# Weights of the last mixture's down product loaded a stage earlier, into memory that the attention output gives up tile by tile

## The chip, the cores and the metric

The kernel runs on one core of a Trainium2 chip. The metric is the device time of one execution in microseconds (us); lower is better. Engine names are those of the profile: PE is the tensor engine's matmul, PEld its weight load, DVE the vector engine, ACT the scalar engine, POOL the GpSimd engine, SP the engine that issues most transfers (DMAs). SPq is SP's queue, PEq that of PE.

## What is computed

Four residual layers over x of 4 batches of 512 tokens, 256 wide. Each adds the output of two blocks in a row: an attention or a mixture of experts, and a feed-forward part or another mixture. Only the last layer (3) is touched in its work:

```python
# layer 3, attention: 16 heads of 64
out = jnp.einsum('bhij,bjd->bhid', attn, v)
out = out.transpose(0, 2, 1, 3).reshape(b, n, HEADS * DIM_HEAD)
return ln(out @ Wout, g_out)                       # [4, 512, 256]
...
# layer 3, mixture: E, K, D, H = (8, 2, 256, 512)
scores = jax.nn.softmax(x @ gate_w.T, axis=-1)
top_scores, sel = jax.lax.top_k(scores, K)         # two experts for each token
...                                                # tokens sorted by expert, x_sorted
h = silu(ragged_dot(x_sorted, w1, gs)) * ragged_dot(x_sorted, w3, gs)
y = ragged_dot(h, w2, gs)                          # w2: [8, 512, 256], the down weights
out = zeros.at[tok_sorted].add(y * scores_sorted[:, None])
...
x = x + mixture(attention(x))
```

## The kernel before

All data are float32. A stage is a block of the program: the five engines run their own instruction streams in it, tied by semaphores, and meet at its end. The order inside each engine is written out by hand. The last layer goes through these stages.

**Attention.** Its result, 16 heads by 64 for all 2048 tokens, stands in `c.out_t` (the same memory as the queries `c.qt`; named `mem_qt` in the profile), 64 KB in each of the 128 partitions: 8 pairs of heads by 2048 tokens.

**Output stage** (`attention_output`). PE multiplies `c.out_t` by the output weights tile by tile (128 tokens each, `project`, L1296 and L1302), in five parts of 4, 4, 4, 2 and 2 tiles (`TAPERED`). After a part's last matmul it raises `y_ready` by one. DVE and ACT normalise the part. The next mixture's router works one part behind: it picks two experts for each token, and POOL writes each token's row twice, by indirect DMAs (L1676), into a table in HBM sorted by expert (`sorted_f`). The second copy of a row comes from a buffer of two halves that ACT fills (`scalar_double`, L1702), so the filling for part 2 waits for the writes of part 0. SP issues the loads of the mixture's gate and up weights at the stage's start (`sync`, L1632, `tw_f_wab`, two of 4 MB), and behind them, in `sync_last`, waits until all rows are written (L1636) and the table of tiles stands (L1638), and loads the first tile of sorted rows.

**Tile stage** (`experts_by_tile`, called for `f3`). 39 tiles of 128 sorted rows, each of one expert. PE runs, for tile t: the gate and up products `ab` (L2223, 32 matmuls), the turn of the next tile's rows `x` (L2205, 2 matmuls), and the down product `y` of the tile before (L2243, 8 matmuls in the profile, `last_product`). POOL (L2178) and DVE (L2302) copy each half of the expert's gate and up weights for a tile two ahead. ACT takes `y` out (L2282) and POOL writes it to HBM by an indirect DMA (L2193). SP's stream of the stage begins with the loads of tiles 1 and 2 (`load_rows`, L2090 and L2091), then issues the load of the down weights, one DMA of 4 MB (L2151, `twd_f_wd`), and then loads a tile whenever one has been used. The first `y` waits for that DMA:

```python
if t == 0:
    pe.wait_ge(tw.wd_loaded, 16)
```

**End.** When all tiles are stored, SP loads the result rows into `com_f_rows` (8 DMAs of 512 KB, L2368) and DVE adds them, weighted, to x (L2378); SP stores x.

Memory is given by stacks from the left and the right; what a stage opens is freed at its end. `c.out_t` is freed with the output stage.

Of the kernel before, what the change touches and what calls it, by code (L numbers as in the profile page):

```python
# [18 lines left out]
ds = bass.ds  # L19

P = 128
B, S, D = 4, 512, 256
T = B * S
# [1123 lines left out]
def attention_output(nc, c, l, ow, later, stack, block, next_part, inputs):  # L1147
# [21 lines left out]
    pn_ready, pn_copied, y_ready, centred, h_ready, link_s = (m.sem(x) for x in ("pn_ready", "pn_copied", "y_ready", "centred", "h_ready", "link"))  # L1169
    mv_ready, rooting, rstd_ready = m.sem("mv_ready"), m.sem("rooting"), m.sem("rstd_ready")  # L1170
    part = next_part(stack, two_banks[:, 1, :], h_ready, ow)
    iw = inputs() if inputs is not None else None

    @block.sync
# [177 lines left out]
class TernaryLinear:  # L1352
# [18 lines left out]
    def sync_last(self, sp):  # L1371
        pass
# [130 lines left out]
    return c  # L1503


def output_memory(nc, stack, c, l):
    m = Memory(nc, stack, f"mem{l}", side="right")
    c.p_null = m.sb("p_null", [P, B, QT, H])
    c.qt = m.sb("qt", [P, HP, T])
    c.out_t = c.qt  # L1510


def attention_memory(nc, stack, c, l):
# [67 lines left out]
class Router:  # L1581
# [6 lines left out]
    def __init__(self, nc, c, mx, src_rows, ready, rw, sorted_rows, r, ahead, stack, x_ps, l_ps, r_ps, xt_of, copy_rows, number, cleared, one_bank, first_rows, parts=EVEN):  # L1588
        m = Memory(nc, stack, f"route_{mx.name}", side="right")
        top = mx.top  # L1590
        self.L, self.begin, self.width = len(parts), [f for f, _ in parts], [n for _, n in parts]
        self.end = [f + n for f, n in parts]
        self.nc, self.c, self.mx, self.ready, self.rw, self.sorted_rows, self.r = nc, c, mx, ready, rw, sorted_rows, r
        self.src_rows, self.src, self.xt_of, self.copy_rows, self.number, self.cleared = src_rows, src_rows[:, :, 0:D], xt_of, copy_rows, number, cleared
        self.ahead, self.wr, self.wr_rows, self.loaded = ahead, rw.wr, rw.wr_rows, rw.loaded
        self.one_bank, self.first_rows = one_bank, first_rows
        self.copies = copy_rows.shape[1] // QT if copy_rows is not None else 0
        self.x_ps, self.l_ps, self.r_ps = x_ps, l_ps, r_ps
        self.lg, self.ex = m.sb("lg", [P, QT, E]), m.sb("ex", [P, NT, E])
        self.largest = m.sb("largest", [P, QT])  # L1600
        self.hot = m.sb("hot", [P, top, NT, E])
        self.tmp, self.red = m.sb("tmp", [P, QT, E]), m.sb("red", [P, QT])
        self.chosen, self.earlier = m.sb("chosen", [P, E]), m.sb("earlier", [P, self.L, E])
        self.sel, self.sel_b = m.sb("sel", [P, NT + 1, E], BF16), m.sb("sel_b", [P, self.L, E], BF16)
        self.desc_i, self.desc = m.sb("desc_i", [P, E], I32), m.sb("desc", [P, E])
        self.base_i, self.base = m.sb("base_i", [P, E], I32), m.sb("base", [P, E])
        self.slot, self.over = m.sb("slot", [P, QT, E]), m.sb("over", [P, QT, E])
        self.picked, self.pos_f = m.sb("picked", [P, top, QT, E]), m.sb("pos_f", [P, top, NT])
        self.parts, self.total, self.kept = m.sb("parts", [P, top, NT, E]), m.sb("total", [P, NT]), m.sb("kept", [P, top, NT])
        if not mx.cap:  # L1610
            self.edge_i, self.edge = m.sb("edge_i", [P, NT], I32), m.sb("edge", [P, NT])
# [10 lines left out]
        self.n_iotas = 2 if mx.cap else 5  # L1622
        self.linked = 0

    def link(self, dve, ins):
# [6 lines left out]
            sp.dma_start(dst, weight).then_inc(semaphore, 16)  # L1632

    def sync_last(self, sp):
        for (semaphore, value), n in zip(self.scattered, self.width):
            sp.wait_ge(semaphore, value + 16 * n * self.mx.top)  # L1636
        if not self.mx.cap:
            sp.wait_ge(self.tabled, 2)  # L1638
        self.first_rows(sp)
# [433 lines left out]
class TileWeights:  # L2073


    def __init__(self, nc, stack, mx, weights, sorted_rows, r, first_tile=None):
# [10 lines left out]
        self.weight_d = weights[2]  # L2087
# [9 lines left out]
    def second(self, nc, stack, mx):  # L2097
        m = Memory(nc, stack, f"twd_{mx.name}")
        self.xs += [m.sb(f"xs{n}", [P, W]) for n in range(self.early, self.G)]
        self.wd = m.sb("wd", [P, E * mx.hidden // P, D])  # L2100
        self.load_d = (self.wd[:], self.weight_d.rearrange("e (k p) f -> p (e k) f", p=P), self.wd_loaded)


def experts_by_tile(nc, c, mx, tw, expert_rows, r, com, ahead=(), soon=(), rel=None):
# [15 lines left out]
    with ExitStack() as stack:  # L2120
# [78 lines left out]
        def _(pe):  # L2199
# [33 lines left out]
            def last_product(t, expert):  # L2233
                if small:
                    pe.wait_ge(ht_copied, t + 1)
                else:
                    pe.wait_ge(hid_ready, t + 1)
                if t == 0:
                    pe.wait_ge(tw.wd_loaded, 16)
                if t >= 2:  # L2240
                    pe.wait_ge(y_copied, t - 1)
                for f in range(FC):
                    last = nc.tensor.matmul(y_ps[t % 2][:], hid_t[t % 2][:, f, :] if small else hid[t % 2][:, P * f:P * (f + 1)], tw.wd[:].rearrange("p (e k) f -> p k e f", k=FC)[:, f, ds(expert, 1), :].rearrange("p a f -> p (a f)"),  # L2243
                                            start=(f == 0), stop=(f == FC - 1))
                last.then_inc(y_ready, 1)

# [97 lines left out]
class Combine:  # L2344
# [1 line left out]

    def __init__(self, nc, c, mx, expert_rows, r, start, dst, stack, side=None, spare=None, soon=B, given=None):
# [4 lines left out]
        rows = [m.sb(f"rows{b}", [P, own, QT, D]) if own else given(b).unsqueeze(1) for b in range(B)]  # L2354
# [309 lines left out]
def build(nc, d, out):  # L2664
# [15 lines left out]
    with ExitStack() as stack:  # L2680
# [19 lines left out]
        def attend(l, iw, iw_stack, bias_of, causal, w_out, next_part, later=(), combine=None, relative=None, ternary=None, inputs=None):  # L2700

            with ExitStack() as outer:
                output_memory(nc, outer, c, l)
# [13 lines left out]
        def cleared(l):  # L2717
            return (c.rows_cleared[l], 16 * 3 * CLEARS)

        def route_output(mx, w_router, r, ahead, waits):  # L2720

            def next_part(stack, bank, h_ready, ow):
                m = Memory(nc, stack, f"turn_{mx.name}", side="right")
                both = m.ps("both", [P, 2 * QT + 1, E])
                rw = RouterWeights(nc, stack, mx, w_router, side="right")
                loads, first_rows = ahead()
                return Router(nc, c, mx, c.h_rows, (h_ready, 1), rw, sorted_rows[mx.name], r, rw.loads + loads, stack, [bank, m.ps("x_ps", [P, S])[:]],
                              both[:, 0:QT, :], both[:, QT:, :], lambda b: c.two_xt[:, b % 2, :, :], c.copy_rows, True, waits, True, first_rows, TAPERED)
            return next_part

        def route_sum(mx, src_rows, ready, rw, r, first_rows, stack):
# [79 lines left out]
        with ExitStack() as inner:  # L2811
# [7 lines left out]
            attend(3, iw, in_stacks[3], band_bias(bands[3]), False, d["L3_cond_Wout"], route_output(f3, ffn["gate_w"], r_f3, f3_weights, []), combine=com)  # L2819
            kept3[0].second(nc, inner, f3)  # L2820
            com = Combine(nc, c, f3, done["f3"], r_f3, c.x, c.x, inner, soon=2)
            experts_by_tile(nc, c, f3, kept3[0], done["f3"], r_f3, com, soon=[kept3[0].load_d])
            with stage(nc) as (stack, block):
                out_stored = Memory(nc, stack, "end").sem("out_stored")

# [33 lines left out]
```

## Time and profile before

| | |
|---|---|
| time, median of 3 runs | 2193.96 us (2191.88, 2193.96, 2194.10) |
| profiled execution: its own time | 2190.84 us |
| its span, first to last instruction | 2189.1 us |
| mean granted clock of TensorE | 0.95 |
| PE busy | 1980.1 us (90% of the span) |
| DVE, ACT, POOL busy | 1120.9, 963.9, 603.0 us |

Times in the profile count from the span's start. The output stage of layer 3 runs from 1825.9 to about 1934 us, the tile stage from about 1936 to 2166, the end to 2189. The three runs lie within 0.1% of each other; the profiled execution is 3.1 us below their median, so differences are worked out inside the one execution and then carried to the median.

### The profile page before, as it was taken

How to read it: one execution, taken by the hardware profiler on the slowest of the kernel's cores; microseconds unless marked ns; L12 is line 12 of the kernel's file. 1: busy time of each engine (PE TensorE's matmuls, PEld its weight loads, DVE VectorE, ACT ScalarE, POOL GpSimd, SP SyncE). 2: the span in 40 equal slices, each digit the busy share in tenths (PEclk: the TensorE clock that was granted, in tenths of full speed). 3: DMA queues.
4: the chain of work that ended last, by engine and by line, in shares of the span. 5: the costliest groups of instructions: out<-in, count | busy, mean ns of one | idle time of the engine just before them, and what ended most of it. 6: DMA issues, size and time to landing. Idle time of an engine off the chain costs nothing. (4 is left out here: it accounts for less than half of the span.)

```text
span 2189.1 us, 46642 instructions
## 1 busy us (share of the span) xinstructions
PE 1980.1 (90%) x16922; PEld 1486.5 (68%) x16922; DVE 1120.9 (51%) x3351; ACT 963.9 (44%) x2533; POOL 603.0 (28%) x911
## 2 busy tenths in 40 slices
PE   6899999988999999699988976988899999959995
PEld 3477777744777777466655655874567777759994
DVE  5388882275888824101115554108578883333333
ACT  2388882155888822111112331214588883211110
POOL 2022210066111104311115343116711111433332
PEclk9999999999999999799998986999989999979997
DMA  3185523000644221333222553631010004131114
GB/s 112 36 253 150 146 82 101 1 10 19 177 110 118 60 78 38 108 112 108 98 87 76 174 172 124 208 110 49 1 43 22 22 12 155 47 123 49 48 46 132
DMA packets 158562, 197.93 MB, mean 90 GB/s; under 512 B 15443, under 2 KB 132142, under 8 KB 158348
## 3 DMA queue, kind: packets, MB, share of 16 engines
q1 hardware_dynamic: 146732, 168.83, 25.3%
q0 software_dynamic: 11616, 26.26, 3.4%
q8 instruction: 132, 2.16, 0.4%
q14 instruction: 82, 0.67, 0.1%
HBM read 120.33 MB, written 88.64 MB: 95 GB/s over the span
## 5 line engine op out<-in xcount | busy, mean ns | idle before, releaser
L1034 ACT ACTIVATE att_pr<-all_h,att_nmax 128x512 f32<-128x512 f32 (+3 forms) x768 | 420.0, 550 | 14.8 <-DVE att_nmax L986 14.8
L1100 PEld LDWEIGHTS att_t_ps<-all_ident,att_pr 64*128 64x128 f32 x3840 | 152.8, 139 | 60.8 <-DVE att_pt L997 27.7
L1296 PE MATMUL out_y_ps<-outw_wo,mem_qt 128*128 128x256 f32 x768 | 180.5, 389 | 0.0
L2002 PE MATMUL exp_f_h_ps<-exp_f_xs_t,cw_f_w 128*128 128x512 f32 (+1 forms) x512 | 173.7, 499 | 1.5 <-DVE exp_f_xs_t L2040 1.5
L2014 PE MATMUL exp_f_y_ps<-cw_f_w,exp_f_hid 128*128 128x256 f32 x768 | 168.4, 379 | 0.0
L1100 PE MATMUL att_t_ps<-all_ident,att_pr 64*128 64x64 f32 x3840 | 163.4, 224 | 1.2 <-DVE att_pt L997 0.5
L1296 PEld LDWEIGHTS out_y_ps<-outw_wo,mem_qt 128*128 128x128 f32 x768 | 145.8, 195 | 25.4 <-issue 6.2
L2014 PEld LDWEIGHTS exp_f_y_ps<-cw_f_w,exp_f_hid 128*128 128x128 f32 x768 | 144.8, 190 | 19.5 <-issue 0.5
L2070 ACT ACTIVATE exp_f_hid<-exp_f_h_ps 128x512 f32<-128x512 f32 (+1 forms) x128 | 62.5, 491 | 216.9 <-PE exp_f_h_ps L2002 216.9
L949 POOL COPY att_rexp<-att_rinv 128x512 f32<-128x512 f32 x96 | 58.6, 611 | 354.1 <-DVE att_rinv L1001 280.1
L2223 PEld LDWEIGHTS til_f_ab_ps<-til_f_xs_t,til_f_now 128*128 128x128 f32 x1248 | 148.2, 195 | 5.5 <-DVE til_f_xs_t L2290 3.4
L2223 PE MATMUL til_f_ab_ps<-til_f_xs_t,til_f_now 128*128 128x128 f32 x1248 | 148.5, 278 | 2.8 <-POOL til_f_now L2178 2.3
L1048 ACT ACTIVATE att_pt<-att_t_ps 128x1024 f32<-128x1024 f32 x120 | 122.9, 1024 | 57.7 <-PE att_t_ps L1100 57.7
L2002 PEld LDWEIGHTS exp_f_h_ps<-exp_f_xs_t,cw_f_w 128*128 128x128 f32 x512 | 100.1, 196 | 69.3 <-issue 61.1
L997 DVE COPY att_pt<-att_t_ps 128x1024 f32<-128x1024 f32 x120 | 146.4, 1220 | 0.0
L1034 ACT ACTIVATION_READ_ACCUMULATOR att_pr<-all_h,att_nmax 128x1 f32 x768 | 145.5, 189 | 0.0
L1981 POOL DMA_INDIRECT expert_f<-exp_f_ys,exp_f_idx x48 | 46.7, 973 | 307.8 <-DVE exp_f_ys L2049 254.4
L113 POOL TENSOR_TENSOR in_qn<-in_qn,all_minus_half 128x16 f32<-128x16 f32 x32 | 114.6, 3582 | 31.1 <-DVE in_qn L547 30.9
L748 PE MATMUL in_q_ps<-inw_wq,all_xt 128*128 128x512 f32 x256 | 115.9, 597 | 0.6 <-ACT all_xt L645 0.6
L2049 DVE COPY exp_f_ys<-exp_f_y_ps 128x512 f32<-128x512 f32 x24 | 16.6, 692 | 162.3 <-PE exp_f_y_ps L2014 162.3
L2040 DVE COPY exp_f_xs_t<-exp_f_x_ps 128x512 f32<-128x512 f32 (+1 forms) x32 | 16.5, 554 | 162.2 <-PE exp_f_x_ps L1993 162.2
L2290 DVE COPY til_f_xs_t<-til_f_x_ps 128x256 f32<-128x256 f32 x39 | 16.6, 425 | 144.5 <-PE til_f_x_ps L2205 144.5
(402 smaller groups left out, 3915.9 us busy)
## 6 DMA issues: line engine op xcount, KB each, us to landing
sorted_c<-all_zero SPq DMA_DIRECT2D x8, 2056.0 KB, 13.1
sorted_f<-all_zero SPq DMA_DIRECT2D x8, 2056.0 KB, 12.0
cw_f_w<-in_L_ffn_w_dram SPq DMA_DIRECT2D x16, 1024.0 KB, 8.6
cw_f_w<-in_L_ffn_W_dram SPq DMA_DIRECT2D x12, 1024.0 KB, 8.3
band<-rev SPq DMA_DIRECT2D x2, 4096.0 KB, 18.6
tw_f_wab<-in_L_ffn_w_dram SPq DMA_DIRECT2D x2, 4096.0 KB, 20.1
com_f_rows<-expert_f SPq DMA_DIRECT2D x12, 512.0 KB, 6.7
tw_c_xs<-sorted_c SPq DMA_DIRECT2D x39, 128.5 KB
```

The lines of the kernel that those rows point to most:

```text
L113: pool.tensor_tensor(value, value, c.minus_half[0:value.shape[0], 0:1].to_broadcast(list(value.shape)), ALU.pow).then_inc(ready, 1)
L748: last = nc.tensor.matmul(q_ps[t % 2][:, n, :], c.xt[:, k, P * t:P * (t + 1)], wq[:, k, S * n:S * (n + 1)], start=(k == 0), stop=(k == KD ...
L949: pool.tensor_copy(rexp[:], group_ap(rinv, G).unsqueeze(3).to_broadcast([P, B, 2, DH])).then_inc(rexp_ready, 1)
L997: nc.vector.tensor_copy(*pt_and_turned(u)).then_inc(t_copied[e % 2], 1)
L1034: nc.scalar.activation(pr[u % 4][:, hh, at], sc[u % 4][:, hh, at], ACT.Exp, scale=-1.0, bias=nmax[:, b, q, h:h + 1], accum_out=rsum[:, b, ...
L1048: nc.scalar.activation(*pt_and_turned(u), ACT.Copy).then_inc(t_copied[e % 2], 1)
L1100: last = nc.tensor.transpose(t_ps[e % 2][:, half, WIDE * hh + kb, :], pr[u % 4][d, hh, P * kb:P * (kb + 1)], c.ident[d, d])
L1296: nc.tensor.matmul(y_ps[b % 2][:, q, :], c.out_t[:, p, P * at:P * (at + 1)], wo[:, p, :], start=(p == 0), stop=False)
L2002: last = nc.tensor.matmul(h_ps[f % 4][:, 0:cap], w1_sb[n][:, k, P * f:P * (f + 1)], xs_t[n][:, k, :], start=(k == 0), stop=(k == KD - 1))
L2014: last = nc.tensor.matmul(y_ps[(YT * n + t // 2) % 2][:, t % 2, :], hid[n][:, f, P * t:P * (t + 1)], w2_sb[n][:, f, :], start=(f == 0), st ...
L2070: nc.scalar.activation(hid[n][:, f, :], h_ps[f % 4][:, 0:cap], func).then_inc(hid_ready, 1)
L2223: last = nc.tensor.matmul(ab_ps[t % 2][:, n, P * f:P * (f + 1)], now[t % 2][:, k, n, P * f:P * (f + 1)], xs_t[t % (AHEAD + 1)][:, k, :], s ...
```

## The change

The down weights' load leaves the tile stage. The new `Router.sync_last` waits on SP until `y_ready` is 2, which is when PE has read the first 8 of 16 tiles of `c.out_t`, and then issues eight DMAs of 512 KB, one for each expert, into that half: pair of heads number e, tokens 0 to 1023, takes expert e's weights. The other half (tokens 1024 to 2047) later takes the result rows, in place of `com_f_rows`. To keep the memory, `c.qt` is opened before `p_null` and, in layer 3, on the stack of the whole layer. In the other attentions the two only swap places. PE's wait asks for eight DMAs' worth of the semaphore.

```diff
 def attention_output(...)
     part = next_part(stack, two_banks[:, 1, :], h_ready, ow)
+    part.projected = y_ready
...
-def output_memory(nc, stack, c, l):
-    m = Memory(nc, stack, f"mem{l}", side="right")
-    c.p_null = m.sb("p_null", [P, B, QT, H])
-    c.qt = m.sb("qt", [P, HP, T])
+def output_memory(nc, stack, c, l, longer):
+    c.qt = Memory(nc, longer, f"mem{l}q", side="right").sb("qt", [P, HP, T])
     c.out_t = c.qt
+    c.p_null = Memory(nc, stack, f"mem{l}", side="right").sb("p_null", [P, B, QT, H])
...
     def sync_last(self, sp):                       # Router
+        if self.down is not None:
+            sp.wait_ge(self.projected, 2)
+            for dst, weight, semaphore in self.down:
+                sp.dma_start(dst, weight).then_inc(semaphore, 16)
         for (semaphore, value), n in zip(self.scattered, self.width):
             sp.wait_ge(semaphore, value + 16 * n * self.mx.top)
...
     def second(self, nc, stack, mx):               # TileWeights
-        self.wd = m.sb("wd", [P, E * mx.hidden // P, D])
-        self.load_d = (self.wd[:], self.weight_d.rearrange("e (k p) f -> p (e k) f", p=P), self.wd_loaded)
+        if not self.by_expert:
+            self.wd = m.sb("wd", [P, E, mx.hidden // P, D])
...
+    def place_down(self, by_expert):
+        self.by_expert = True
+        self.wd = by_expert
+        self.loads_d = [(self.wd[:, e, :, :], self.weight_d[e].rearrange("(k p) f -> p k f", p=P), self.wd_loaded) for e in range(E)]
...
                 if t == 0:
-                    pe.wait_ge(tw.wd_loaded, 16)
+                    pe.wait_ge(tw.wd_loaded, 16 * E if tw.by_expert else 16)
...
+            def f3_down():
+                kept3[0].place_down(c.out_t[:, :, 0:T // 2].rearrange("p e (k f) -> p e k f", f=D))
+                return kept3[0].loads_d
+
+            def result_rows(b):
+                return c.out_t[:, 2 * b:2 * b + 2, T // 2:T].rearrange("p k (t d) -> p k t d", d=D)
...
-            com = Combine(nc, c, f3, done["f3"], r_f3, c.x, c.x, inner, soon=2)
-            experts_by_tile(nc, c, f3, kept3[0], done["f3"], r_f3, com, soon=[kept3[0].load_d])
+            com = Combine(nc, c, f3, done["f3"], r_f3, c.x, c.x, inner, soon=2, pairs=result_rows)
+            experts_by_tile(nc, c, f3, kept3[0], done["f3"], r_f3, com)
```

On SP, before, from the loads of the gate and up weights to the load of tile 3 (`TENSOR_LOAD` and `ISA` read a tile's number and work out its address; the branches are the stage's border; `all_zero` and `twd_f_xs` are the three buffers of sorted rows):

```order
L1632 DMA tw_f_wab<-in_L_ffn_w_dram 128x16x512 x2
L2090 TENSOR_LOAD r_f_tile
L2090 ISA x2
L2091 ISA
L2091 DMA all_zero<-sorted_f 128x257
...
L2146 UNCONDITIONAL_BRANCH
...
L2091 DMA twd_f_xs<-sorted_f 128x257
L2151 DMA twd_f_wd<-in_L_ffn_w_dram 128x32x256
L2090 TENSOR_LOAD r_f_tile
```

And with the change, the same stretch (`mem3q_qt` is `c.out_t`):

```order
L1633 DMA tw_f_wab<-in_L_ffn_w_dram 128x16x512 x2
L1639 DMA mem3q_qt<-in_L_ffn_w_dram 128x4x256 x8
L2095 TENSOR_LOAD r_f_tile
L2095 ISA x2
L2096 ISA
L2096 DMA all_zero<-sorted_f 128x257
...
L2158 UNCONDITIONAL_BRANCH
...
L2096 DMA twd_f_xs<-sorted_f 128x257
L2095 TENSOR_LOAD r_f_tile
```

The 4 MB load has left the place behind the rows of tile 2, and eight loads stand behind the gate and up weights, a stage earlier and ahead of SP's wait for the written rows. Every other instruction of SP stands where it stood.

On PE, with the change, the first tiles of the tile stage:

```order
L2217 MATMUL til_f_x_ps<-all_ident,all_zero 128x128 x2
...
L2235 MATMUL til_f_ab_ps<-til_f_xs_t,til_f_now 128x128 x16
L2217 MATMUL til_f_x_ps<-all_ident,twd_f_xs 128x128 x2
...
L2235 MATMUL til_f_ab_ps<-til_f_xs_t,til_f_now 128x128 x16
L2217 MATMUL til_f_x_ps<-all_ident,twd_f_xs 128x128 x2
L2255 ISA
L2255 MATMUL til_f_y_ps<-mem3q_qt,til_f_hid 128x256
```

PE's stream is the same but for the operand of the down product, which was `twd_f_wd`; the first `y` still stands behind two `ab` and three `x`. POOL, ACT and DVE have the same instructions in the same order as before, DVE with the result rows' new place.

## Rows read from the trace of the kernel before

**Rows 1.** The chain that ended last, in order of time: start, us, what.

```profile
1938.41 15.00 DMA twd_f_wd<-in_L_ffn_w_dram
...
1953.66 3.25 PE til_f_y_ps L2243 x8
1956.90 3.98 PE til_f_ab_ps L2223 x32
1960.89 0.22 PE til_f_x_ps L2205 x2
1961.11 1.73 PE til_f_y_ps L2243 x8
1962.83 3.57 PE til_f_ab_ps L2223 x32
```

**Rows 2.** Timeline, start of the tile stage: start, us, engine, line, what, idle before.

```profile
1945.52 1.04 POOL L2178 COPY til_f_now<-tw_f_wab 128x1024 f32 x1 [4.86 <-PE til_f_ab_ps L2223]
...
1946.02 0.69 DVE L2330 TENSOR_TENSOR til_f_hid<-til_f_hid,til_f_ab_ps 128x512 f32<-128x512 f32 x1
...
1949.76 0.38 PE L2205 MATMUL til_f_x_ps<-all_ident,twd_f_xs 128*128 128x128 f32 x2
...
1950.18 0.42 DVE L2290 COPY til_f_xs_t<-til_f_x_ps 128x256 f32<-128x256 f32 x1 [2.71 <-PE til_f_x_ps L2205]
...
1951.44 0.33 SPq L2091 DMA_DIRECT2D all_zero<-sorted_f  x1
...
1953.66 3.25 PE L2243 MATMUL til_f_y_ps<-twd_f_wd,til_f_hid 128*128 x8 [3.51 <-DMA twd_f_wd<-in_L_ffn_w_dram]
```

**Rows 3.** Windows: busy of PE, PEld, DVE, ACT, POOL, granted clock, DMA share, GB/s.

```profile
1953.50:1954.00 0.50, 0.34 (x2) 0.33 (x3) 0.00 (x0) 0.00 (x0) 0.00 (x0) 1.00 0.00 0
...
1954.50:1955.00 0.50, 0.50 (x3) 0.35 (x2) 0.00 (x0) 0.00 (x0) 0.00 (x0) 0.50 0.00 0
...
1957.50:1958.00 0.50, 0.50 (x6) 0.50 (x5) 0.00 (x0) 0.00 (x0) 0.00 (x0) 0.86 0.00 0
```

**Rows 4.** Issue to landing, tile loads at the tile stage's start (L2091).

```profile
DMA to landing us min/median/max: 2.1/2.2/2.3
```

**Rows 5.** Timeline of the output stage, PE.

```profile
1841.32 3.72 PE L1296 MATMUL out_y_ps<-outw_wo,mem_qt 128*128 128x256 f32 x16
...
1854.56 3.72 PE L1296 MATMUL out_y_ps<-outw_wo,mem_qt 128*128 128x256 f32 x16
...
1869.73 0.69 PE L1302 MATMUL out_y_ps<-out_null_w,out_pn_t 16*128 16x256 f32 x2
```

**Rows 6.** Windows of the output stage, columns as in rows 3.

```profile
1840.00:1845.00 5.00, 5.00 (x23) 3.62 (x21) 0.00 (x0) 0.00 (x0) 0.00 (x0) 1.00 1.04 387
...
1870.00:1875.00 5.00, 5.00 (x25) 3.64 (x25) 4.17 (x16) 1.23 (x4) 1.27 (x2) 1.00 0.00 0
1875.00:1886.00 11.00, 11.00 (x61) 8.95 (x61) 0.00 (x0) 2.60 (x6) 7.95 (x8) 1.00 0.24 85
```

**Rows 7.** The result rows' eight loads (L2368): ns, first and last start; landing.

```profile
L2368 SPq DMA_DIRECT2D com_f_rows<-expert_f x8: 359/504/1360, 2166.4 to 2172.4; - x8
...
DMA to landing us min/median/max: 4.1/6.8/8.6
```

**Rows 8.** Waits on SP's queue, 1870 to 1936 us: total, times, longest.

```profile
SPq L1636 <- DMA sorted_f<-all_xt,r_f_pos: 101.1, 2, 96.8
```

**Rows 9.** Timeline of the output stage, ACT.

```profile
1898.61 1.06 ACT L1702 ACTIVATE all_xt<-all_h 128x1024 f32<-128x1024 f32 x1
```

**Rows 10.** Timeline of the output stage, POOL.

```profile
1884.78 0.97 POOL L1676 DMA_INDIRECT sorted_f<-all_xt,r_f_pos  x1 [0.30 <-issue]
1894.02 0.23 POOL L106 TENSOR_SCALAR out_mv<-out_mv 128x4 f32<-128x4 f32 x1 [8.26 <-DVE out_mv L1254]
...
1902.48 0.97 POOL L1676 DMA_INDIRECT sorted_f<-all_xt,r_f_pos  x1 [0.30 <-issue]
```

**Rows 11.** Issue to landing of part 0's eight writes (L1676).

```profile
DMA to landing us min/median/max: 2.7/2.8/3.6
```

More of the change, by code:

```diff
@@ L1622, in __init__ @@
         self.n_iotas = 2 if mx.cap else 5
+        self.down = self.projected = None
         self.linked = 0
@@ L2086, in __init__ @@
         self.loads = [(self.wab[:, :, n, :], w.rearrange("e (k p) f -> p (e k) f", p=P), self.loaded) for n, w in enumerate(weights[0:2])]
-        self.weight_d = weights[2]
+        self.weight_d, self.by_expert = weights[2], False
     def load_rows(self, sp, t):
@@ L2099, in second @@
         self.xs += [m.sb(f"xs{n}", [P, W]) for n in range(self.early, self.G)]
[L2100 to L2101 removed]
+        if not self.by_expert:
+            self.wd = m.sb("wd", [P, E, mx.hidden // P, D])
+            self.load_d = (self.wd[:].rearrange("p e k f -> p (e k) f"), self.weight_d.rearrange("e (k p) f -> p (e k) f", p=P), self.wd_loaded)
+    def place_down(self, by_expert):
+        self.by_expert = True
+        self.wd = by_expert
+        self.loads_d = [(self.wd[:, e, :, :], self.weight_d[e].rearrange("(k p) f -> p k f", p=P), self.wd_loaded) for e in range(E)]
 def experts_by_tile(nc, c, mx, tw, expert_rows, r, com, ahead=(), soon=(), rel=None):
@@ L2242, in last_product @@
                 for f in range(FC):
-                    last = nc.tensor.matmul(y_ps[t % 2][:], hid_t[t % 2][:, f, :] if small else hid[t % 2][:, P * f:P * (f + 1)], tw.wd[:].rearrange("p (e k) f -> p k e f", k=FC)[:, f, ds(expert, 1), :].rearrange("p a f -> p (a f)"),
+                    last = nc.tensor.matmul(y_ps[t % 2][:], hid_t[t % 2][:, f, :] if small else hid[t % 2][:, P * f:P * (f + 1)], tw.wd[:, ds(expert, 1), f, :].rearrange("p a f -> p (a f)"),
                                             start=(f == 0), stop=(f == FC - 1))
@@ L2344, with __init__ @@
 class Combine:
-    def __init__(self, nc, c, mx, expert_rows, r, start, dst, stack, side=None, spare=None, soon=B, given=None):
+    def __init__(self, nc, c, mx, expert_rows, r, start, dst, stack, side=None, spare=None, soon=B, given=None, pairs=None):
         m = Memory(nc, stack, f"com_{mx.name}", side=side)
@@ L2353, in __init__ @@
         own = 0 if given is not None else mx.top if spare is None else 1
-        rows = [m.sb(f"rows{b}", [P, own, QT, D]) if own else given(b).unsqueeze(1) for b in range(B)]
+        if pairs is not None:
+            rows = [pairs(b) for b in range(B)]
+        else:
+            rows = [m.sb(f"rows{b}", [P, own, QT, D]) if own else given(b).unsqueeze(1) for b in range(B)]
         self.pieces = [[(k, 0, rows[b][:, k, :, :]) for k in range(max(own, 1))] + ([] if spare is None else [(1, t, ap) for t, ap in spare(b)]) for b in range(B)]
@@ L2698, in input_weights, with attend @@
             return InputWeights(nc, l, group(f"L{l}_cond_", g=d[f"L{l}_cond_{g}"]), d["cond_64"], d[mask], stack)
-        def attend(l, iw, iw_stack, bias_of, causal, w_out, next_part, later=(), combine=None, relative=None, ternary=None, inputs=None):
+        def attend(l, iw, iw_stack, bias_of, causal, w_out, next_part, later=(), combine=None, relative=None, ternary=None, inputs=None, keep=None):
             with ExitStack() as outer:
-                output_memory(nc, outer, c, l)
+                output_memory(nc, outer, c, l, keep or outer)
                 ow = OutputWeights(nc, l, w_out, d[f"L{l}_cond_g_out"], d["cond_64"], outer, ternary)
@@ L2718, in cleared, with route_output @@
             return (c.rows_cleared[l], 16 * 3 * CLEARS)
-        def route_output(mx, w_router, r, ahead, waits):
+        def route_output(mx, w_router, r, ahead, waits, down=None):
             def next_part(stack, bank, h_ready, ow):
@@ L2726, in next_part @@
                 loads, first_rows = ahead()
-                return Router(nc, c, mx, c.h_rows, (h_ready, 1), rw, sorted_rows[mx.name], r, rw.loads + loads, stack, [bank, m.ps("x_ps", [P, S])[:]],
-                              both[:, 0:QT, :], both[:, QT:, :], lambda b: c.two_xt[:, b % 2, :, :], c.copy_rows, True, waits, True, first_rows, TAPERED)
+                router = Router(nc, c, mx, c.h_rows, (h_ready, 1), rw, sorted_rows[mx.name], r, rw.loads + loads, stack, [bank, m.ps("x_ps", [P, S])[:]],
+                                both[:, 0:QT, :], both[:, QT:, :], lambda b: c.two_xt[:, b % 2, :, :], c.copy_rows, True, waits, True, first_rows, TAPERED)
+                if down is not None:
+                    router.down = down()
+                return router
             return next_part
@@ L2817, in f3_weights @@
                 return kept3[0].loads, kept3[0].first_rows
-            attend(3, iw, in_stacks[3], band_bias(bands[3]), False, d["L3_cond_Wout"], route_output(f3, ffn["gate_w"], r_f3, f3_weights, []), combine=com)
+            def f3_down():
[3 more added lines that the diff above has]
+                return c.out_t[:, 2 * b:2 * b + 2, T // 2:T].rearrange("p k (t d) -> p k t d", d=D)
+            attend(3, iw, in_stacks[3], band_bias(bands[3]), False, d["L3_cond_Wout"], route_output(f3, ffn["gate_w"], r_f3, f3_weights, [], f3_down), combine=com,
+                   keep=inner)
             kept3[0].second(nc, inner, f3)
-            com = Combine(nc, c, f3, done["f3"], r_f3, c.x, c.x, inner, soon=2)
-            experts_by_tile(nc, c, f3, kept3[0], done["f3"], r_f3, com, soon=[kept3[0].load_d])
+            com = Combine(nc, c, f3, done["f3"], r_f3, c.x, c.x, inner, soon=2, pairs=result_rows)
+            experts_by_tile(nc, c, f3, kept3[0], done["f3"], r_f3, com)
             with stage(nc) as (stack, block):
```

## Prediction

> **What bounds the kernel now.** I read the chain that ended last first, since only what stands on it can be won or lost. Across the tile stage it is PE alone, tile after tile: 0.22 us to turn a tile's rows, 1.73 us for a down product `y`, 3.57 us for the gate and up products `ab`, together 5.52 us [rows 1]. It is broken in one place. Ahead of the first `y` stands a transfer, the down weights, issued at 1938.41 and 15.00 us long. What follows it is slow as well: the first `y` takes 3.25 us where the next takes 1.73, and the `ab` behind it 3.98 where the next takes 3.57 [rows 1].
>
> The timeline of that place tells how long PE stood still. It had turned tile 2's rows by 1949.76 + 0.38 = 1950.14 and started `y` at 1953.66, with 3.51 us of idle time ended by that DMA [rows 2]. The reader is to see there that nothing else was missing: tile 0's hidden row was ready at 1946.02 + 0.69 = 1946.71 [rows 2].
>
> The windows of half a microsecond then explain the slow matmuls. The granted clock is 1.00 (2.4 GHz) until about 1954, 0.50 (1.2 GHz) in the window from 1954.50, though PE is busy all through it, and rises in the window from 1957.50 [rows 3]. PE did nothing but wait in the 3.51 us ahead, so I take the fall to be the wait's.
>
> **The change part by part.**
>
> *The wait removed.* Three terms, all on PE's chain: 3.51 us of idle time, 3.25 - 1.73 = 1.52 us of the slow `y`, 3.98 - 3.57 = 0.41 us of the slow `ab`. Sum 5.44 us. The lower bound is 3.51, if the clock falls there for another reason; the upper one is 5.44 plus the 0.16 us by which matmuls that follow each other overlap (a turn is 0.38 us long in the timeline and 0.22 on the chain), 5.60. I take 5.44, because the windows show no other idle time ahead of the fall that would explain it.
>
> *What is late next.* `y` then starts at 1950.14 and ends at 1951.87, and the `ab` of tile 2 can follow at once: its rows are copied at 1950.18 + 0.42 = 1950.60, POOL's half of its weights at 1945.52 + 1.04 = 1946.56 [rows 2]. It ends at 1951.87 + 3.57 = 1955.44, and PE then wants the rows of tile 3. SP issued their load at 1951.44 [rows 2], and what released it, tile 0's index being taken, doesn't hang on `y`. Such loads land 2.1 to 2.3 us after issue at this stage's start [rows 4], so by 1953.74: 1.7 us to spare, where before it was seven. This is the next wait if I am wrong, and it costs nothing as long as that load lands within 4.0 us. The old one went out while the 4 MB were still on their way; the new one has the engines to itself.
>
> *The load moved.* SP may issue when the second part's last matmul is done: 1869.73 + 0.69 = 1870.42 [rows 5]. Until the row writes of part 0 begin, the transfer engines have nothing to do (share 0.00 from 1870 to 1875), and then 85 GB/s for the writes, against 387 when they were full at 1840 [rows 6]. How long do eight loads of 512 KB take? The trace has eight of just this size and shape, the result rows: first issue at 2166.4, last at 2172.4, the slowest landing 8.6 us after its issue, so all by 2181.0, at most 14.6 us [rows 7]. One load of 4 MB took 15.00. I take 15.0, so 1885.4. With part 0's writes shared in (8 x 128 rows x 1028 bytes = 1.05 MB, a quarter of the 4.19 MB, 3.8 us) it is 1889.2. PE wants the weights at 1950.14: 61 us ahead. Here the Trainium skill speaks against the change ("DMA: Bandwidth & Descriptors", section "Anatomy of one DMA — SWDGE (gpsimd) path", fitted for POOL's transfers): each DMA costs about 2.0 us fixed and its bytes at 436 GB/s. Eight of 512 KB one after the other would, as an estimate by that page, take 25.6 us, and one of 4 MB 11.6, which makes the split a loss; what that would do is the third rival below. The row shows eight that overlap, and I go by the row.
>
> *What hides the load.* PE: 16 matmuls of the projection took 3.72 us at 1841.32, with the engines full, and 3.72 at 1854.56, when they were nearly idle [rows 5], so cost 0. SP: behind the new wait stand only its waits for the written rows, of which one alone lasted 96.8 us [rows 8], and then the first tile's load; eight issues end 6 to 7 us after 1870.42. Part 0's row writes are the one user beside the load. ACT needs them landed at 1898.61, when it refills the first half of the copy buffer for part 2 [rows 9]; POOL issues the last of them at 1884.78, is next needed at 1894.02, after 8.26 us of idle time, and first takes part 2's copy at 1902.48 [rows 10]. They land in 2.7 to 3.6 us now [rows 11]. If none of them could land before the load is through, it would be 1889.2 + 3.6 = 1892.8, still 5.8 us early. Cost 0.
>
> *The rest.* SP's stream in the tile stage is one issue shorter, off the chain: 0. The result rows come in the same eight loads of 128x4x256, only to another place: 0. In all three attentions the queries' memory moves by 1 KB (`p_null`, 256 values of 4 bytes). The projection reads that memory at 16 offsets of 512 bytes, and the ones in [rows 5] take 3.72 us each, so 0. POOL's, ACT's and PE's streams hold the same instructions in the same order.
>
> **Sum.** 3.51 + 1.52 + 0.41 = 5.44 us off the profiled execution's 2190.84 gives 2185.40. The median of the runs shown is 3.12 us higher for reasons that the profile can't tell; carried over, 2193.96 - 5.44 = **2188.52 us**, 0.25% faster. What a measurement of this kernel can tell from no change is about 0.2%, 4.4 us, so the forecast stands only 1 us clear of it.
>
> **Rivals.**
>
> *Only the wait goes.* The 1.93 us of slow matmuls needn't come back: the clock could fall in this stretch in any case, or the executions behind the median may not have it at all. For it: the fall comes behind the wait, when PE is busy again, and not within it. Against it: the clock was still 1.00 when `y` began [rows 3], so nothing but the work or the idleness just before can have brought it down. The saving is then 3.51, the time 2190.45, which counts as no change. The Trainium skill adds that the number of cold matmuls of one and the same kernel differs from run to run ("TensorE: Matmul & The Clock Gate", section "Part 1: The HAM clock gate (the \"warmup\" mystery)"); no run here shows that yet. Chance 0.22.
>
> *The wait moves.* The change does what it says, but tile 3's rows, or the weights' copies for tile 3, come late and PE waits again. The rows would have to take 4.0 us instead of 2.3; each us beyond that is a us lost, and if they came at 1958.9 the wait of 3.51 would be whole again, with its clock: 2193.96. Nothing competes with that load any more, so 0.05.
>
> *The load collides in the output stage; slower.* Part 0's row writes are starved by the load, ACT's refill at 1898.61 waits, POOL's writes of part 2 move back and with them the end of the stage, at most us for us. To eat the 5.44 us the writes would have to land at 1904.1; to be slower by 4.4 us, at 1908.5, 38 us after the load was issued, which would give 2198.4 and more. 4 MB took 15.0, and that is why this has 0.04. By the skill's fixed cost for each DMA (the page named above) the load would last until 1896.0 and, with 3.8 us for sharing and 3.6 for the last write, the refill would be 4.8 us late: 0.6 us left of the sum, 2193.3, no change; since the row has the eight in 14.6 us, that has 0.02.
>
> *More than the sum.* If the executions behind the median, which are 3.1 us longer, lose part of that at this very place, the saving is 6 to 8 us: 2187. Chance 0.05.
>
> **How the numbers follow.** The forecast itself has 0.62, with 2187 to 2190 for what medians of this kernel scatter (its three runs spread over 2.2 us). The range for 8 in 10 reaches over the first rival and the last, 2186.3 to 2191.6; outside remain 0.07 for the moved wait and the serial load, 0.04 for the collision and some 0.05 of the tails. Faster by over 0.2% means below 2189.57: of the forecast's 0.62 about 0.54, 0.05 of the last rival and 0.04 of the first, 0.63. Slower: 0.04. The same: 0.33.
>
> **What would show it.** In the profile after: eight loads issued at about 1870 and landed before 1890; no wait of PE on a DMA between its first `ab` and the stage's end; the first `y` at 1.7 to 1.9 us; a granted clock of 1.00 from the second `ab` to the last; the period of 5.52 us unchanged; the gap of PE at the stage's start (rows of tile 0, first weight copies) as long as before. I am wrong if PE shows a wait in front of tile 3's turn, if the clock falls near 1954 without a wait, if ACT waits at its third refill, or if anything ahead of 1870 us differs.

## The result and the profile after

| | before | changed |
|---|---|---|
| median (lowest to highest), 15 runs each, side by side | 2192.17 us (2189.60 to 2196.47) | 2185.88 us (2184.53 to 2191.31) |
| profiled execution: its own time, span | 2190.84, 2189.1 us | 2184.57, 2182.8 us |
| mean granted clock | 0.950 | 0.953 |
| PE busy | 1980.1 us | 1974.5 us |

The ratio is 0.9975, 95% interval 0.9966 to 0.9983: faster by a quarter of a per cent. On the 2193.96 us from which the prediction started, that is 2188.5 us (2186.5 to 2190.2). The 15 runs of before have a lower median, 2192.17, than the three that were known then.

First the chain that ended last, with the stretch that answers to [rows 1] (start, us, what).

```profile
1949.45 0.22 PE til_f_x_ps L2217 x2
1949.67 1.73 PE til_f_y_ps L2255 x8
1951.40 3.57 PE til_f_ab_ps L2235 x32
1954.97 0.22 PE til_f_x_ps L2217 x2
1955.19 1.73 PE til_f_y_ps L2255 x8
```

No transfer stands on it any more, and the first `y` and the `ab` behind it have the lengths of all later ones, 1.73 and 3.57 us. The timeline of the same place answers to [rows 2].

```profile
1949.29 0.38 PE L2217 MATMUL til_f_x_ps<-all_ident,twd_f_xs 128*128 128x128 f32 x2
...
1949.51 1.89 PE L2255 MATMUL til_f_y_ps<-mem3q_qt,til_f_hid 128*128 x8
1949.71 0.42 DVE L2302 COPY til_f_xs_t<-til_f_x_ps 128x256 f32<-128x256 f32 x1 [2.71 <-PE til_f_x_ps L2217]
...
1950.98 0.33 SPq L2096 DMA_DIRECT2D all_zero<-sorted_f  x1
```

`y` follows the turn of tile 2 without idle time. The rows of tile 3 are asked for at 1950.98, after as many us of the stage as before, and the chain above turns them at 1954.97 without a wait.

The windows answer to [rows 3] and [rows 6] (busy of PE, PEld, DVE, ACT, POOL, granted clock, DMA share, GB/s).

```profile
1870.00:1875.00 5.00, 5.00 (x26) 3.90 (x24) 4.14 (x16) 1.70 (x4) 1.27 (x2) 1.00 0.74 248
...
1880.00:1886.00 6.00, 6.00 (x36) 4.97 (x35) 0.38 (x2) 1.76 (x4) 4.03 (x5) 0.96 1.06 356
1886.00:1888.00 2.00, 2.00 (x6) 1.55 (x6) 1.69 (x11) 0.37 (x1) 0.00 (x0) 0.50 0.22 68
...
1954.50:1955.00 0.50, 0.50 (x7) 0.50 (x6) 0.00 (x0) 0.00 (x0) 0.17 (x1) 1.00 0.00 0
```

At 1954.50, where the clock stood at 0.50 before, it is 1.00. The transfer engines, empty from 1870 to 1875 before, now carry the load, and are full until about 1886. (The 0.50 at 1886 is older than the change: before, the same two us had 0.50 too. The last section comes back to it.)

The load itself, by its line (ns shortest, median, longest issue, first and last start; landing), answers to [rows 7]:

```profile
L1639 SPq DMA_DIRECT2D mem3q_qt<-in_L_ffn_w_dram x8: 368/512/1670, 1870.0 to 1875.9; - x8
...
DMA to landing us min/median/max: 3.9/7.7/12.3
```

Part 0's eight writes, which go out beside it, land like this, against [rows 11]:

```profile
DMA to landing us min/median/max: 4.6/6.1/7.3
```

SP's waits from 1865 to 1936 us (total, times, longest) answer to [rows 8]:

```profile
SPq L1641 <- DMA sorted_f<-all_xt,r_f_pos: 55.3, 2, 50.4
SPq L1639 <- PE out_y_ps L1303: 38.8, 1, 38.8
```

The writes are three us later to land, and nobody notices: SP still waits 50.4 us for the last of them, having first waited for the projection. POOL's next work, of part 1, starts where it did (1893.52, that is 68.06 us into the output stage, before 68.06 [rows 10]), and of ACT's three refills of the copy buffer (its lines from 1895 to 1926) only the last, at 1923, waits for writes, as before (4.97 us, before 5.15):

```profile
L1707 ACT ACTIVATE all_xt<-all_h x3: 631/635/1060, 1898.1 to 1923.0; 128x512 f32<-128x512 f32 x2, 128x1024 f32<-128x1024 f32 x1
...
  DMA sorted_f<-all_xt,r_f_pos: 5.0, 1
```

**Where the time came from.** The profiled executions differ by 6.27 us. PE's first matmul of the output stage comes 0.50 us earlier (1825.96, now 1825.46), ahead of anything that the change does; the turn of tile 2 comes 0.47 us earlier, that of tile 3 5.91 (1960.72, now 1954.81). So 5.44 us lie between those two turns, the sum of the prediction to the hundredth. The rest is for the most part the last transfer: the first result rows took 5.27 us on the chain before, and now 4.86:

```profile
2160.90 4.86 DMA mem3q_qt<-expert_f
```

That difference is scatter and not the new place. In the old place the same piece of the chain takes 4.83 and 4.87 us in runs 2 and 6 below; in the new one it takes from 4.83 (run 1) to 5.21 us (run 8).

### The profile page after: what moved, and what is told of

The parts are those of the page before. It is cut to its first block and busy times, and to the rows that moved or that the text cites. A ratio compares the mean times of both kernels' runs of the same rounds, so it can differ in the third digit from the quotient of the medians.

```text
span 2182.8 us, 46649 instructions
## 1 busy us (share of the span) xinstructions
PE 1974.5 (90%) x16922; PEld 1483.9 (68%) x16922; DVE 1120.6 (51%) x3351; ACT 963.9 (44%) x2533; POOL 602.8 (28%) x911
## 5 line engine op out<-in xcount | busy, mean ns | idle before, releaser
L1048 ACT ACTIVATE att_pt<-att_t_ps 128x1024 f32<-128x1024 f32 x120 | 122.9, 1024 | 57.6 <-PE att_t_ps L1100 57.6
L1084 PE MATMUL att_s_ps<-mem3k_kt,mem3q_qt 64*128 64x384 f32 (+3 forms) x512 | 89.4, 453 | 0.0
L1125 PE MATMUL att_o_ps<-att_pt,mem0k_v 128*64 128x128 f32 x1280 | 87.2, 279 | 0.7 <-DVE mem0q_qt L1008 0.5
```

The source lines that it names most:

```text
L1048: nc.scalar.activation(*pt_and_turned(u), ACT.Copy).then_inc(t_copied[e % 2], 1)
L1084: last = nc.tensor.matmul(s_ps[(2 * u + hh) % 3][:, P * first:P * (first + q + 1)], c.qt[d, i, tok], c.kt[d, b, 0:P * (q + 1)], start=Fals ...
L1125: last = nc.tensor.matmul(o_ps[DH * hh:DH * (hh + 1), place(G, q, b), :], c.v[:, QT * b + kb, :], pt[u % 4][:, P * block:P * (block + 1)], ...
```

## The experiments

Runs 1 to 6 are one execution each (2193.65, 2192.37, 2190.69, 2193.06, 2188.59 and 2195.57 us). Single executions start the output stage anywhere from 1824.93 to 1830.75 us, though the work ahead of it is the same. So experiments are compared by stretches inside the last layer, from the starts in PE's timeline: S is the first matmul of the output stage, x(t) the turn of tile t.

| kernel | S | S to x(0) | x(0) to x(2) | x(2) to x(3) |
|---|---|---|---|---|
| before | 1825.96 | 110.35 | 13.45 | 10.96 |
| changed | 1825.46 | 110.41 | 13.42 | 5.52 |
| changed, second series | 1825.37 | 110.31 | 13.39 | 5.52 |
| 1 late place | 1829.46 | 110.13 | 13.43 | 10.93 |
| 2 busy wait | 1829.09 | 110.22 | 13.39 | 9.09 |
| 3 idle again | 1825.91 | 110.26 | 13.40 | 11.13 |
| 4 load at the end | 1830.75 | 113.25 | 13.74 | 5.52 |
| 5 load after four parts | 1829.40 | 110.35 | 13.44 | 5.51 |
| 6 load first | 1827.48 | 110.49 | 22.36 | 5.52 |
| 7 warm | 1824.93 | 110.21 | 11.30 | 5.52 |

The theory: the wait for the down weights was late only because of its moment of issue, and PE's idleness there brought the clock down. The main rival: only the idle time goes, and the clock falls there anyway.

**1. Late place.** The changed kernel, with the eight loads issued where the 4 MB load was.

```diff
-            attend(3, ..., route_output(f3, ffn["gate_w"], r_f3, f3_weights, [], f3_down), combine=com,
+            attend(3, ..., route_output(f3, ffn["gate_w"], r_f3, f3_weights, []), combine=com,
                    keep=inner)
+            late = f3_down()
...
-            experts_by_tile(nc, c, f3, kept3[0], done["f3"], r_f3, com)
+            experts_by_tile(nc, c, f3, kept3[0], done["f3"], r_f3, com, soon=late)
```

> The changed kernel with one part undone: the eight loads of the down weights go into the same half of the attention output, but are issued in the tile stage behind the rows of tiles 1 and 2, where the one load of 4 MB was. Theory (the gain is when the load is issued, not where it lands or in how many pieces): PE waits 3 to 4 us for the weights ahead of the first down product, the clock falls behind it, that product takes about 3.3 us and the next gate and up products about 4.0; the time is that of the kernel before, 2190 to 2194. Rival (the new memory or the split gives part of it): the wait is under 2 us or the time stays near 2186.

PE's timeline:

```profile
1956.88 3.25 PE L2255 MATMUL til_f_y_ps<-mem3q_qt,til_f_hid 128*128 x8 [3.48 <-DMA mem3q_qt<-in_L_ffn_w_dram]
1959.93 4.18 PE L2235 MATMUL til_f_ab_ps<-til_f_xs_t,til_f_now 128*128 128x128 f32 x32
```

The wait is back at 3.48 us (3.51 before), with the slow `y` and `ab`; 10.93 us from x(2) to x(3) where before has 10.96. The new place in memory and the split into eight give nothing that shows (0.03 us); the gain of this stretch hangs on the moment of issue.

**2. Busy wait.** The kernel before, with 30 matmuls that nobody reads ahead of the wait.

```diff
                 if t == 0:
+                    if not small:
+                        keep_turning(nc, c, y_ps[1][:], 30)
                     pe.wait_ge(tw.wd_loaded, 16)
```

> The kernel before, with 30 small bf16 matmuls into a free PSUM bank put ahead of PE's wait for the down weights, so that PE works while it waits. Theory (the clock fell because PE idled in that wait): PE starts the first down product as late as before, but at 2.4 GHz: 1.7 to 1.9 us in place of 3.25, the gate and up products behind it 3.6 to 3.7 in place of 3.98, so 1.9 us of the 5.44 come back with the load left where it was. Rival (the clock falls there for another reason): 3.2 and 4.0 us as before, nothing comes back.

PE's timeline:

```profile
1952.70 0.38 PE L2205 MATMUL til_f_x_ps<-all_ident,twd_f_xs 128*128 128x128 f32 x2
1952.92 3.44 PE L119 MATMUL til_f_y_ps<-all_before,all_ones_b 128*128 128x256 bf16 x30
1956.39 1.99 PE L2245 MATMUL til_f_y_ps<-twd_f_wd,til_f_hid 128*128 x8
1958.21 3.73 PE L2223 MATMUL til_f_ab_ps<-til_f_xs_t,til_f_now 128*128 128x128 f32 x32
1961.79 0.38 PE L2205 MATMUL til_f_x_ps<-all_ident,all_zero 128*128 128x128 f32 x2
```

The weights come as late as before (issued at 1941.43, landed 14.8 us later), and `y` starts at 1956.39, as the unread matmuls end. PE was busy meanwhile, and `y` then takes 1.99 us instead of 3.25. From x(2) to x(3) it takes 9.09 us, 1.87 less than before: of the terms 1.52 and 0.41 (1.93 together) nearly all comes back, and the term 3.51 stays. At this place the clock falls because PE stands idle, and not because the weights come late.

**3. Idle again.** The changed kernel, with PE waiting, ahead of the first `y`, for something else that comes late (tile 3's rows).

```diff
                     pe.wait_ge(tw.wd_loaded, 16 * E if tw.by_expert else 16)
+                    if not small:
+                        pe.wait_ge(xs_loaded[0], 32)
```

> The changed kernel, with PE made to wait ahead of the first down product for the rows of tile 3, which land at about 1953.2: an idle time of about 3.5 us at the old place, with no 4 MB transfer on its way. Theory (idle time alone brings the clock down): the product then takes 3.2 us and the next gate and up products about 4.0, and the tile stage ends 5.0 to 5.6 us later than in the changed kernel. Rival (the transfer or its landing had to do with the fall): 1.7 and 3.6 us, and the stage ends only 3.1 to 3.6 us later.

PE's timeline, and then the windows:

```profile
1953.62 3.48 PE L2257 MATMUL til_f_y_ps<-mem3q_qt,til_f_hid 128*128 x8 [3.67 <-DMA all_zero<-sorted_f]
1956.89 3.97 PE L2235 MATMUL til_f_ab_ps<-til_f_xs_t,til_f_now 128*128 128x128 f32 x32
1960.70 0.38 PE L2217 MATMUL til_f_x_ps<-all_ident,all_zero 128*128 128x128 f32 x2
```

```profile
1953.00:1953.50 0.50, 0.00 (x0) 0.00 (x0) 0.00 (x0) 0.00 (x0) 0.00 (x0) 1.00 0.00 0
1953.50:1954.00 0.50, 0.38 (x2) 0.36 (x3) 0.00 (x0) 0.00 (x0) 0.00 (x0) 0.96 0.00 0
1954.00:1954.50 0.50, 0.50 (x3) 0.41 (x2) 0.00 (x0) 0.00 (x0) 0.00 (x0) 0.50 0.00 0
```

With the weights long there, 3.67 us of idle time alone bring the fall: 11.13 us from x(2) to x(3), 5.61 more than the changed kernel's 5.52, of which 1.94 are slow matmuls. As in [rows 3], the clock is 1.00 through the idle time and 0.50 from shortly after PE resumes. So runs 2 and 3 show both directions at this place, and the main rival falls.

The Trainium skill describes this kind of loss ("TensorE: Matmul & The Clock Gate", section "HAM oscillation — how this bites in real kernels"): PE waiting on a transfer between groups of matmuls is throttled, so that the next group starts slow. The trace agrees, with 1.93 to 1.94 us of slow matmuls behind 3.5 to 3.7 us of idle time (before, run 1, run 3). The same page warns that the number of slow matmuls of one kernel differs from run to run (section "What's actually happening"). At this wait that can't be judged, since no kernel that has it was profiled twice; three executions of three kernels split the loss a little differently (`y` 3.25, 3.25, 3.48 on PE's timeline), and it is 1.93 or 1.94 us in each.

**4. Load at the end.** The changed kernel, with SP waiting for all five parts of the projection.

```diff
         if self.down is not None:
-            sp.wait_ge(self.projected, 2)
+            sp.wait_ge(self.projected, 5)
```

> The changed kernel with the eight loads held back until all five parts are projected (about 1913 us), so that they run beside the row writes of parts 2 to 4, which stand on the path to the stage's end. Theory (writes and loads share the engines; writes take up to 7.3 us to land, as beside the load now, in place of 2.9): ACT's last refill of the copy buffer, at 1923.0 now, moves to at most 1927.5, POOL needs it at 1928.6, so the output stage ends within 0.5 us of now, the weights land by 1932, and the time stays within 1 us of the changed kernel's. Rival (writes land only when the load is through, at about 1928 to 1932): the refill comes at 1929 or later and the stage ends 2 to 5 us later.

SP's timeline, the landing of POOL's last two writes (issued at 1933.91 and 1935.19), and PE's timeline at the turn of tile 0:

```profile
1918.70 10.11 SPq L1639 DMA_DIRECT2D mem3q_qt<-in_L_ffn_w_dram  x8
1941.89 0.36 SPq L2096 DMA_DIRECT2D all_zero<-sorted_f  x1
```

```profile
DMA to landing us min/median/max: 5.6/5.9/6.1
```

```profile
1944.00 0.69 PE L2217 MATMUL til_f_x_ps<-all_ident,all_zero 128*128 128x128 f32 x2 [14.86 <-PEq L92]
```

This missed what I expected: the stage is 2.84 us longer up to x(0) (113.25, changed 110.41). The way is not the one that the rival had named. ACT's last refill waits longer (8.85 us, changed 4.97), about as the theory had it, and POOL issues its last write 104.44 us after S in both. But the last two writes take 5.6 and 6.1 us to land beside the load, where the changed kernel's take 2.7, and SP, which waits for them, asks for tile 0's rows 111.14 us after S instead of 108.22: 2.92 us. The collision is real, and is paid where the end of the stage waits for a write.

**5. Load after four parts.** The same line with 4 in place of 2.

> The changed kernel, with SP's wait raised from two parts projected to four, so that the eight loads go out about 20 us later than in the changed kernel, beside the writes of the middle parts and some 20 us ahead of the stage's end. Between the changed kernel (stage not longer, turn of tile 0 at 110.4 us from the output stage's first matmul) and the one with the load at the end of the projection (113.3 us). Theory (the load costs only where a write that the stage's end waits for is still under way beside it): the load is through before the last part's writes, the turn of tile 0 comes at 110.4 to 110.9 us. Rival (a load beside any of the later writes, or a late refill of the copy buffer behind it, lengthens the stage): 111.5 to 113.5 us. In both the first y starts without a wait and takes 1.7 to 1.9 us.

SP's timeline, and the landing of POOL's writes from 1890 to 1940 us:

```profile
1905.15 8.63 SPq L1639 DMA_DIRECT2D mem3q_qt<-in_L_ffn_w_dram  x8
1937.57 0.36 SPq L2096 DMA_DIRECT2D all_zero<-sorted_f  x1
```

```profile
DMA to landing us min/median/max: 2.6/2.9/7.6
```

Some writes land late here too (7.6 us at worst), and ACT waits for them at two refills instead of one, yet x(0) comes 110.35 us after S, as before: the last two writes, issued after the load has passed, land in 2.6 and 2.8 us. Together with run 4 this shows that it matters which writes are late: those of the end. Loads issued at 44.5 us (changed) and 75.8 us after S are free, and one at 88.0 us costs 2.8.

**6. Load first.** The kernel before, with the 4 MB load ahead of the rows of tiles 1 and 2.

```diff
-            for t in range(tw.early, G):
-                load(sp, t)
             for dst, src, semaphore in soon:
                 sp.dma_start(dst, src).then_inc(semaphore, 16)
+            for t in range(tw.early, G):
+                load(sp, t)
```

> The kernel before, with one line moved: in the tile stage SP issues the 4 MB load of the down weights ahead of the rows of tiles 1 and 2 instead of behind them. Theory (the down weights' wait is set only by the moment of issue): the load goes out about 1.4 us earlier, so PE's wait of 3.5 us ahead of the first y shrinks to about 2.0 us, as long as the rows of tiles 1 and 2 overtake the 4 MB; y and the ab behind it stay slow (3.2 and 3.9 us). Rival (rows behind a large load come in only when it is through): the rows of tile 1 land some 15 us later instead of 2.2, PE waits 6 to 8 us ahead of the turn of tile 1 and has no wait left, or little, ahead of y. Read inside the tile stage, from the turn of tile 0 to the turn of tile 3: before 24.0 us; theory 22.5; rival 25 to 28.

PE's timeline, SP's, and the chain, which holds the load of tile 1's rows:

```profile
1937.97 0.67 PE L2205 MATMUL til_f_x_ps<-all_ident,all_zero 128*128 128x128 f32 x2 [12.09 <-PEq L92]
...
1953.28 0.69 PE L2205 MATMUL til_f_x_ps<-all_ident,twd_f_xs 128*128 128x128 f32 x2 [6.34 <-DMA twd_f_xs<-sorted_f]
...
1960.55 1.89 PE L2243 MATMUL til_f_y_ps<-twd_f_wd,til_f_hid 128*128 x8
```

```profile
1937.93 0.37 SPq L2149 DMA_DIRECT2D twd_f_wd<-in_L_ffn_w_dram  x1
1939.06 9.07 SPq L2091 DMA_DIRECT2D twd_f_xs<-sorted_f  x2
```

```profile
1939.06 14.18 DMA twd_f_xs<-sorted_f
```

And the windows ahead of x(1), columns as in [rows 3]:

```profile
1952.00:1952.50 0.50, 0.00 (x0) 0.00 (x0) 0.00 (x0) 0.00 (x0) 0.00 (x0) 0.75 0.27 84
1952.50:1953.00 0.50, 0.00 (x0) 0.00 (x0) 0.00 (x0) 0.00 (x0) 0.00 (x0) 0.50 0.07 23
```

My theory fails here and the rival holds. Tile 1's 132 KB land 14.18 us after their issue, when the 4 MB are through, against 2.1 to 2.3 us [rows 4], and two issues keep SP for 9.07 us instead of 1.45. PE waits 6.34 us ahead of x(1), the `ab` of tile 1 is slow, and x(0) to x(3) takes 27.88 us instead of 24.41. So inside the tile stage neither of the two orders tried was good: either the tile rows or the weights were late. On the queue of POOL, writes beside a load of the same size landed within 7.3 us (changed kernel). The Trainium skill gives a reason for the difference ("DMA: Bandwidth & Descriptors", section "Queues, rings and completion order"): what one queue holds is taken in order on each transfer engine, and an engine goes round between the queues for which it has work. Both rows agree with it.

This run also shows the clock fall while PE still stands idle: it was 1.00 until 1952.0 and is 0.50 before PE, idle for 6.34 us, resumes at 1953.28. The prediction had counted for its first rival that the fall came only with PE busy again; behind this longer wait no matmul stands between the idleness and the fall.

**7. Warm.** The changed kernel, with matmuls that nobody reads in PE's two idle stretches ahead of the first `ab`.

```diff
         part.tensor_last(pe)
+        if l == 3:
+            keep_turning(nc, c, y_ps[1][:, 2:4, :].rearrange("p t d -> p (t d)"), 36)
...
             for t in range(AHEAD):
                 turn_x(t)
+            if not small:
+                keep_turning(nc, c, y_ps[1][:], 16)
```

> The changed kernel, with matmuls that nobody reads: 36 of 512 columns at the end of PE's part of the last output stage, where it stands idle for 12 us, and 16 of 256 columns between the turns of tiles 0 and 1 and the first ab, where it waits 2.3 us for the weight copies. Theory (the clock falls because PE stands idle, and PE's chain alone sets the tile stage's length): the first ab is granted 1.00 from its start and takes 3.6 to 3.9 us instead of 6.0; the stage is 2.1 to 2.5 us shorter from the turn of tile 0 to that of tile 3; the time is 2 us under that of the changed kernel on the same chip, about 0.1%. Rival (the clock's state at the first ab does not depend on this work, or the work itself delays the turn of tile 0): no gain, or 1 to 2 us lost.

PE's timeline, and the windows:

```profile
1935.14 0.41 PE L2219 MATMUL til_f_x_ps<-all_ident,all_zero 128*128 128x128 f32 x2 [1.13 <-PEq L92]
1935.39 1.91 PE L119 MATMUL til_f_y_ps<-all_before,all_ones_b 128*128 128x256 bf16 x16
1938.22 3.81 PE L2237 MATMUL til_f_ab_ps<-til_f_xs_t,til_f_now 128*128 128x128 f32 x32 [0.92 <-POOL til_f_now L2192]
```

```profile
1926.00:1928.00 2.00, 2.00 (x6) 0.76 (x5) 1.86 (x6) 0.00 (x0) 1.49 (x2) 0.50 0.25 88
1928.00:1930.00 2.00, 2.00 (x9) 0.73 (x7) 1.79 (x8) 0.00 (x0) 1.60 (x2) 0.73 0.36 132
1930.00:1932.00 2.00, 2.00 (x11) 0.94 (x10) 0.24 (x2) 0.00 (x0) 0.44 (x1) 1.00 0.19 66
```

The clock is up by 1930, five us ahead of x(0), and the first `ab` takes 3.81 us where the changed kernel's takes 6.02. x(0) to x(2) is 2.12 us shorter and x(0) not later. The time is 2183.24 us (2181.94 to 2185.08, 5 runs), a ratio of 0.9962 (0.9948 to 0.9975) to before: the best of all, though its interval overlaps that of the changed kernel, and the stretch is the surer measure. The two pieces were not tried one by one.

**8. The changed kernel once more,** in the series of runs 5 to 7.

> The changed kernel once more, beside the others on the same chip, to be compared with the one that has work added in the idle time and with the kernel before. Theory: a ratio to the kernel before of 0.997 to 0.998, the turn of tile 3 5.4 to 6 us after the start of y(0), x(2) to x(3) 5.5 us. Rival (the gain measured is partly chance of the runs): a ratio of 0.999 or more.

2185.62 us (2184.71 to 2187.18, 6 runs), ratio 0.9970 (0.9958 to 0.9982), and the same 5.52 us from x(2) to x(3). The gain repeats.

## Why the prediction was right, step by step

*The three terms.* The forecast's 3.51 + 1.52 + 0.41 = 5.44 us are the 5.44 us between the turns of tiles 2 and 3. Run 2 gives the last two apart from the first (1.87 of 1.93), and run 3 brings all three back (5.61) with no 4 MB load on its way. The mechanism held as well as the number.

*What is late next.* Nothing: after the turn of tile 0, PE waits for no transfer in the whole tile stage. The rows of tile 3 were in time, with the period at once 5.52 us. Run 6 shows what that margin is worth, and that the rival in which the wait moves was a real mechanism, only not one that this change sets off: it needs a large load ahead on SP's queue, and the change takes that load out of the way.

*The load.* 15.0 us forecast, 18.8 with part 0's writes shared in; measured some 16 us with them (1870 to about 1886), 18.2 as the upper bound (last issue at 1875.9, slowest landing 12.3). The fixed 2.0 us for each DMA that the Trainium skill gives ("DMA: Bandwidth & Descriptors", section "Anatomy of one DMA — SWDGE (gpsimd) path") would, as an estimate, have eight one after the other need 25.6 us. These eight overlap: the last was issued 5.9 us after the first, and all had landed 18.2 us after it at most. The working has one slip: POOL's copy at 1902.48 [rows 10] belongs to part 1, not part 2, whose copies follow only from 1916 on. At POOL the margin was wider than I said, so the prices of the third rival, us for us, were upper bounds; no number of the sum hangs on it.

*The cover.* I bounded the writes of part 0 by the end of the load (landing at 1892.8 at the latest). They land 7.3 us after issue at worst, so that the first, issued at 1875.18, is there by 1882.5, with the engines full until 1886: they share with the load and don't queue behind it. The cost is 0 either way. Run 4 gives the price where there is no cover: 2.8 us, by the last writes' landing. It would have left about half of the gain.

*What I left at nothing.* The result rows' place is worth nothing, as I had it: the 0.41 us between the two profiles is within the scatter of the others. One of my signs of being wrong came true by the letter, that something ahead of 1870 us differs: S comes 0.50 us earlier. It is not the change's doing, since S lies between 1825.96 and 1829.09 in three profiles with the old places in memory (before, runs 2 and 6) and between 1824.93 and 1830.75 in seven with the new.

*The time.* The step of 5.44 us was carried to a median of three runs, 2193.96. Fifteen runs have 2192.17 and 2185.88, and the latter is 0.4 us below the range that I gave: the three runs that I started from happened to lie high. From 2192.17 the sum would have given 2186.73. The medians differ by 6.3 us, and by 6.2 beside runs 5 to 7 (2191.79 and 2185.62). The ratio's interval holds 5.44 us (0.9975) in its middle, and no run shows where more would come from.

## What to carry to other kernels

A transfer that is late costs its wait and, when the wait leaves the tensor engine idle for some microseconds, slow matmuls behind it (here 1.9 us on 3.5): count both, and where the transfer can't come earlier, matmuls that nobody reads win the second part back (1.87 us in run 2). A load belongs where the queue that issues it has nothing small and urgent behind it, and where no write that a stage's end waits for lands beside it; the memory for that can be what the stage itself gives up bit by bit. Compare a change of a few us by the stretch of the trace where it acts, since the time of a whole execution scatters by more.

## What was not expected of the hardware

- The same work ahead of the output stage ends up to 5.8 us apart between executions (S from 1824.93 to 1830.75 in ten profiles). The changed kernel's 15 runs spread likewise, ten from 2184.53 to 2187.59 and five from 2188.98 to 2191.31 us. No experiment here looked for the cause.
- A load of 132 KB behind 4 MB on the same queue kept SP itself in its issues for 9.07 us (1.45 without), so what stands behind it on SP is late as well.
- Writes that land in 2.4 to 3.0 us alone (changed kernel, from 1886 us on) take 4.6 to 7.3 beside the 4 MB (changed kernel) and up to 8.2 in run 4.
- The clock also falls where the profile shows no idle time of PE. In the output stage, before as with the change, the projection of one tile takes 5.16 us where others take 3.6 to 3.7, at a clock of 0.50, and ahead of it stand sixteen matmuls of 8 columns. PE's timeline before, and the window:

```profile
1884.10 1.95 PE L1747 MATMUL turn_f_both<-rw_f_wr,all_xt 128*128 128x8 f32 x16
...
1886.27 5.16 PE L1296 MATMUL out_y_ps<-outw_wo,mem_qt 128*128 128x256 f32 x16
```

```profile
1886.00:1888.00 2.00, 2.00 (x8) 1.59 (x6) 1.63 (x10) 0.37 (x1) 0.00 (x0) 0.50 0.18 66
```

The same sixteen at 1863.94 have no fall behind them, and in runs 1 and 2 the fall comes a part later. No run took this apart. It doesn't reach the sum: S to x(0) is the same to within 0.4 us in all kernels but that of run 4.
